# Token-side layer-1 products moved down in TensorE's order, in both batches

## The chip, the cores and the metric

The kernel runs on all 8 cores of one Trainium2 chip. Each core has two of the sixteen batch rows, and all cores run the same program with no exchange between them. The metric is the device time of the slowest core, in microseconds, as the median of several runs. The engines are TensorE (PE; PEld is its weight load), VectorE (DVE), ScalarE (ACT), GpSimd (POOL) and SyncE (SP, which here only issues DMAs); each works through its own list of instructions in order, and semaphores tie the lists together.

## What is computed

The reference is four residual blocks in a row: a causal attention without biases, a feed-forward, an attention with biases and layer-norm scales, and the same feed-forward again. The feed-forward is the part that the change touches:

```python
x = x + attn_a(layernorm(x)); x = x + ffn(layernorm(x))
x = x + attn_b(layernorm(x)); x = x + ffn(layernorm(x))

def coupling_net(h):                      # 128 -> 128 -> 64 -> 32 -> 1 per token
    h = gelu(h @ w1 + b1); h = gelu(h @ w2 + b2); h = gelu(h @ w3 + b3)
    return sigmoid(h @ w4 + b4)

def ffn(x):
    gf = global_net(x.mean(axis=1))       # a gate per batch row, three small layers
    out = x
    for _ in range(3):
        tf = coupling_net(out)
        coupling = 0.1 + adaptive_range * (0.7 * gf + 0.3 * tf - 0.5) * 2.0
        out = out + coupling * twist(out) # twist swaps quarters of a token, with signs
    return out
```

## The kernel before

Each core holds its two batch rows (256 tokens of 128 features each) in SBUF throughout. The program has two passes, p = 0 (causal attention, then feed-forward) and p = 1 (attention with biases, then feed-forward). Within a pass the attention goes over 2 x 4 units of four heads; the feed-forward of the pass's first row (batch 0 here) starts while the second row (batch 1) still ends its attention.

Every engine's order is written out by hand in the function `run`. TensorE's order of the feed-forward is `feed_forward(p)` (L1160 to L1199), called once for each pass; what follows it stands at L1220 to L1265. The steps themselves are in `feed_forward_steps`, and each takes a batch b and, where it is repeated, the cycle k:

- `layer1(b)` (L730) multiplies the transposed tokens by w1 for the first cycle. `layer1_tokens(b)` (L737) computes the token-side products: the tokens times w1 and times the twisted w1, side by side, 2 products of 256 columns, each in two records. The later cycles never multiply by w1 again: because each cycle changes a token by a factor per token times its twist, VectorE gets the next layer-1 input from these two products with a scale for each token.
- VectorE does that in `copy_w` (L854, copies half of the products out of PSUM), `scale_w` (L859), `offset` (L848, from the gate), `prepare_u` (L868) and `next_u` (L877). TensorE then transposes the new state in `turn_u` (L744).
- `layer2` (L767), `layer3` (L773) and `layer4` (L781) each wait on ScalarE's function of the layer before: `gelu1` (L815), `gelu2` (L820), `gelu3` (L825). `tanh_tokens` (L830) follows layer 4, and `token_coupling` (L894) on VectorE uses it.
- `gate_layer(b, 0..2)` (L754, L757, L760) is the small net of the gate, each layer behind ScalarE's `gate_activation` (L801, L803, L806). In a row's first cycle layer 4 also waits for the last of these (L780), since its result lies in the same PSUM bank.
- `busy(bank, n)` (L223) issues n products of zeros that nothing reads; they keep TensorE occupied.
- In the first row's first cycle the attention of the second row is finished in between: `turn_o` (L426) transposes its output, VectorE divides by the sums (`normalise`, L618 to L627), `turn_y` (L434) and `project` (L441) follow, and `add_residual` (L636) adds it to X, from which batch 1's normalisation and its feed-forward start.

In pass 0 VectorE does batch 0's final update and GpSimd batch 1's; in pass 1 GpSimd does batch 0's (L966 to L991) and VectorE batch 1's.

Of the kernel before, what the change touches and what calls it, by code (L numbers as in the profile page):

```python
# [1018 lines left out]
def run(nc, S, block, pre, ln, att, ffs, out):  # L1019
# [27 lines left out]
    def _(pe):  # L1047
# [112 lines left out]
        def feed_forward(p):  # L1160

            ff, B = ffs[p], NB * p + 1
            att.times_v(B, G - 1)
            ff.layer1(0)
            ff.gate_layer(0, 0)
            ff.layer2(0, 0)
            ff.gate_layer(0, 1)
            att.turn_o(B)
            ff.layer1_tokens(0)
            ff.layer3(0, 0)  # L1170
            ff.gate_layer(0, 2)
            att.turn_y(B)
            ff.layer4(0, 0)
            att.project(B)
            ff.turn_u(0, 1)
            busy(0, 1)
            busy(0, 1)
            ff.layer2(0, 1)
            busy(0, 2)
            ff.layer3(0, 1)  # L1180
            busy(0, 2)
            ff.turn(1)
            ff.layer4(0, 1)
            busy(0, 2)
            ff.layer1(1)
            ff.turn_u(0, 2)
            ff.gate_layer(1, 0)
            ff.layer1_tokens(1)
            ff.layer2(0, 2)
            ff.layer2(1, 0)  # L1190
            ff.gate_layer(1, 1)
            busy(0, 1)
            ff.layer3(0, 2)
            ff.layer3(1, 0)
            ff.gate_layer(1, 2)
            busy(0, 1)
            ff.layer4(0, 2)
            ff.layer4(1, 0)
            busy(0, 5)  # L1199
# [15 lines left out]
        for u in range(2, UNITS - 2):  # L1215
            unit(0, u)
        last_units(0)
        feed_forward(0)

        busy(0, 9)  # L1220
# [27 lines left out]
        for u in range(2, UNITS - 2):  # L1248
            unit(1, u)
        last_units(1)  # L1250
        feed_forward(1)
        ffs[1].turn_u(1, 1)
        busy(0, 2)
# [431 lines left out]
```

How the kernel before makes its waits and increments, by code:

```python
def wait(eng, sem, value):  # L51
    if value > 0:
        eng.wait_ge(sem, value)
# [99 lines left out]
    def clear():  # L153
        pool, q = nc.gpsimd, nc.gpsimd
        q.memset(S["zeros_h"][:], 0.0).then_inc(S["busy_ready"], 1)
        q.memset(S["minus_half"][:], -0.5)
        q.memset(S["max_row"][:], 0.0).then_inc(S["zeroed"], 1)
        pool.wait_ge(S["zeroed"], 1)
        q.affine_select(out=S["max_row"][:], in_=S["max_row"][:], compare_op=ALU.not_equal, fill=1.0,
                        base=-SL, pattern=[[-DH, HG]], channel_multiplier=1).then_inc(S["max_rowed"], 1)
        q.memset(S["mw"][:], 0.0)
        q.memset(S["vx"][:], 0.0).then_inc(S["zeroed"], 1)
        pool.wait_ge(S["zeroed"], 2)
        for w in range(2):
            ones = S["vx"][:].rearrange("p a t (n e) -> p (a t n) e", e=VB)[:, :, 32 * w + DH:32 * w + DH + 1]
            last = q.memset(ones, 1.0)
        last.then_inc(S["wv_ones"], 1)
# [1 line left out]
    def max_rows(engine, groups):  # L170
        engine.wait_ge(S["max_rowed"], 1)
        for g in groups:
            dst, src = S["km"][SL:P, g, :, :], S["max_row"][SL:P, :].unsqueeze(2).broadcast_to([P - SL, HG, T])
            if engine is nc.scalar:
                last = nc.scalar.activation(dst, src, ACT.Identity)
            else:
                last = engine.tensor_copy(dst, src)
        last.then_inc(S["km_rows"], 1)
# [1 line left out]
    def high_parts(ph):  # L180
        act = nc.scalar
        act.wait_ge(S["w%s_in_sem" % ph], 16)
        for n, name in enumerate(("wq", "wk")):
```

## Time and profile before

| | |
|---|---|
| median of 3 runs | 162.78 us (161.93 to 163.53) |
| span of the profiled execution, slowest core (core 5) | 161.1 us |
| spans of the eight cores | 157.6 to 161.1 us |
| busy, PE / PEld / DVE / ACT / POOL | 88 / 54 / 72 / 57 / 40 % of the span |
| feed-forward of pass 0, of pass 1 | about 57 to 90 us, about 133 to 159 us |

The profile gives the span from the first to the last instruction; of the profiled execution nothing else is given, and the median of the runs is 1.68 us above this span. Times in a timeline are counted from the start of the span. A row merges neighbouring instructions of one line ("x4"): its start, then the time from the first one's start to the last one's end. What stands in brackets is how long the engine had been idle before it and what ended that; "issue" means that nothing which the profile shows was waited for.

### The profile page before, as it was taken

To read this page: it belongs to the slowest core of one execution; us is meant where nothing else is said; L and a number is where in the kernel's file an instruction comes from. 1 tells how busy PE (TensorE), PEld (TensorE's weight loads), DVE (VectorE), ACT (ScalarE), POOL (GpSimd) and SP (SyncE) were. 2 spreads that over 40 slices of the span, in tenths; PEclk is the share of its full clock that TensorE was granted. 3 is DMA by queue.
4 is the path that set the end of the run, shared out by engine and by line. 5 is a ranking of instruction groups with operands and counts; after the bars stand their busy time and mean duration, and the time that the engine had idled before them with its cause. 6 is when DMAs were issued, how large, how long until landed. Compare 5 with 4: busy or idle time off the path is not lost.

```text
span 161.1 us, 2797 instructions; the slowest of 8 cores (157.6 to 161.1 us)
## 1 busy us (share of the span) xinstructions
PE 141.5 (88%) x959; PEld 87.6 (54%) x959; DVE 116.6 (72%) x304; ACT 92.5 (57%) x221; POOL 65.0 (40%) x115
## 2 busy tenths in 40 slices
PE   6579997999999799899958995999999899989880
PEld 2146666677666455364534483777766545446230
DVE  5585968648865538898996889787996605975992
ACT  8235295868866744362552484787886694445230
POOL 7412046485635750503761533033370220189600
PEclk9978999999999999999995599999999999999999
DMA  5710000000000000000000000000000000000011
GB/s 89 222 78 0 0 4 0 2 0 8 0 0 4 0 0 0 0 4 0 0 2 0 0 0 0 4 0 0 2 4 0 0 4 0 2 0 0 5 32 33
DMA packets 1678, 2.01 MB, mean 12 GB/s; under 512 B 128, under 2 KB 1280, under 8 KB 1664
## 3 DMA queue, kind: packets, MB, share of 16 engines
q1 hardware_dynamic: 1664, 1.83, 4.2%
q8 instruction: 8, 0.13, 0.3%
q14 instruction: 6, 0.05, 0.1%
HBM read 1.57 MB, written 0.26 MB: 11 GB/s over the span
## 4 chain that ended last, share of the span: by engine, by line
PE 61%; DVE 18%; ACT 9%; issue 4%; DMA 3%; POOL 1%; SPq 1%; DVEq 0%
PE ps L362 8%; PE ps L223 7%; PE ps L413 7%; PE ps L394 6%; PE ps L375 5%; DVE rmax L570 4%; DMA const_in<-const 3%; ACT probs L495 3%; PE ps L737 2%; PE ps L335 2%; PE ps L391 2%; PE ps L767 2%; PE ps L331 2%; PE ps L773 2%; PE ps L332 2%
## 5 line engine op out<-in xcount | busy, mean ns | idle before, releaser
L570 DVE TENSOR_REDUCE rmax<-ps 128x2 f32<-128x512 f32 (+1 forms) x56 | 36.6, 687 | 10.1 <-PE ps L366 4.9
L495 ACT ACTIVATE probs<-ps 128x384 f32<-128x384 f32 (+1 forms) x64 | 33.3, 542 | 14.3 <-PE ps L391 7.5
L223 PE MATMUL ps<-zeros_h 128*128 128x512 bf16 x103 | 32.6, 424 | 1.4 <-POOL zeros_h L156 1.4
L647 POOL TENSOR_TENSOR km<-qk,const_in 96x512 fp32r<-96x512 f32 (+1 forms) x13 | 16.0, 1234 | 34.7 <-DVE qk L551 17.9
L362 PE MATMUL ps<-km,qk 96*128 96x512 f32 x56 | 23.5, 472 | 1.7 <-DVE qk L551 1.4
L257 POOL TENSOR_TENSOR rstd<-veps,minus_half 128x2 f32<-128x2 f32 x8 | 5.8, 722 | 35.9 <-DVE veps L252 35.8
L413 PE MATMUL ps<-probs,vx 128*32 128x256 f32 (+1 forms) x256 | 17.8, 358 | 1.0 <-DVE probs L586 1.0
L223 PEld LDWEIGHTS ps<-zeros_h 128*128 128x128 bf16 x103 | 9.3, 109 | 10.0 <-issue 5.4
L394 PE MATMUL ps<-qk,km 128*128 128x256 f32 x64 | 13.5, 307 | 0.7 <-ACT probs L495 0.7
L656 POOL TENSOR_SCALAR_AFFINE_SELECT probs<-probs 128x256 f32<-128x256 f32 x30 | 11.4, 405 | 6.5 <-ACT probs L495 6.4
L815 ACT ACTIVATE h<-ps,wf_in 128x256 f32<-128x256 f32 x12 | 5.6, 474 | 13.3 <-PE ps L744 10.5
L394 PEld LDWEIGHTS ps<-qk,km 128*128 128x128 f32 x64 | 9.9, 188 | 6.0 <-ACT probs L495 2.3
L362 PEld LDWEIGHTS ps<-km,qk 96*128 96x128 f32 x56 | 10.3, 197 | 4.4 <-DVE qk L551 1.9
L375 PE MATMUL ps<-const_in,mw 128*32 128x128 f32 x64 | 10.4, 288 | 1.9 <-DVE mw L578 1.8
L479 ACT ACTIVATE km<-qk,const_in 96x256 fp32r<-96x256 f32 x24 | 11.3, 503 | 0.8 <-DVE qk L549 0.6
L413 PEld LDWEIGHTS ps<-probs,vx 128*32 128x32 f32 x256 | 8.5, 109 | 5.7 <-issue 1.6
L390 PE MATMUL ps<-qk,km 128*128 128x128 f32 x32 | 9.7, 302 | 1.5 <-ACT probs L495 1.5
L391 PE MATMUL ps<-qk,km 128*128 128x256 f32 x32 | 10.1, 333 | 0.0
L549 DVE TENSOR_TENSOR qk<-ps,qk 32x256 fp32r<-32x256 f32 x16 | 6.7, 420 | 4.5 <-ACT qk L465 2.3
L486 ACT ACTIVATE qk<-ps 32x256 fp32r<-32x256 f32 x16 | 6.0, 377 | 6.2 <-PE ps L375 5.7
L551 DVE SCALAR_TENSOR_TENSOR qk<-ps,wb_in,qk 32x256 fp32r<-32x256 f32 x16 | 7.7, 479 | 1.7 <-ACT qk L467 1.3
L825 ACT ACTIVATE h<-ps,wf_in 64x128 f32<-64x128 f32 x12 | 4.1, 361 | 7.8 <-PE ps L773 7.7
(147 smaller groups left out, 283.8 us busy)
## 6 DMA issues: line engine op xcount, KB each, us to landing
wf_in<-weights_f SPq DMA_DIRECT2D x1, 436.0 KB, 6.3
wb_in<-weights_b SPq DMA_DIRECT2D x1, 389.0 KB, 6.7
X<-x_in SPq DMA_DIRECT2D x2, 128.0 KB, 4.1
wa_in<-weights_a SPq DMA_DIRECT2D x1, 256.0 KB, 4.3
y_out<-X SPq DMA_DIRECT2D x2, 128.0 KB, 1.9
const_in<-const SPq DMA_DIRECT2D x1, 194.5 KB, 5.4
```

The lines of the kernel that those rows point to most:

```text
L223: nc.tensor.matmul(S["ps"][0:rows, bank, :], S["zeros_h"][:, 0:rows], S["zeros_h"][:], start=True, stop=True)
L362: last = pe.matmul(m, qk[0:SL, g, 0, t * P:(t + 1) * P], km[0:SL, g, heads, 0:keys], start=True, stop=True)
L375: last = pe.matmul(TR[SL:P, t * P:(t + 1) * P], mw[:, u % 2, t, :], ident, start=True, stop=True)
L390: pe.matmul(s[:, T:3 * P], km[:, g, i, P:T], q[:, P:T], start=True, stop=True)
L391: last = pe.matmul(s[:, 0:T], km[:, g, i, 0:P], q, start=False, stop=True, skip_group_check=True)
L394: last = pe.matmul(s[:, c * T:(c + 1) * T], km[:, g, i, c * P:(c + 1) * P], q, start=True, stop=True)
L413: last = pe.matmul(O[32 * i:32 * i + 32, n * T + skip:(n + 1) * T], vx[:, b, c, col:col + 32], probs[:, u % 2, i, c * T:(c + 1) * T - skip ...
L479: last = act.activation(km[0:SL, g, i, :], qk[0:SL, g, 1, :].bitcast(F32), ACT.Copy, scale=S["const"]["head_rows"][0:SL, i:i + 1])
L495: act.activation(probs[:, u % 2, i, 0:cols], ST[i % 2][:, 0:cols], ACT.Exp, scale=scale).then_inc(S["ex"], 1)
L570: dve.reduce_max(rmax[:, u % 2, t, heads], MX[n % 3][:, 0:cols].rearrange("p (i k) -> p i k", k=keys), AX).then_inc(S["red"], 1)
L647: pool.tensor_tensor(km[0:SL, g, 0:n, :], qk[0:SL, g, 1, :].bitcast(F32).unsqueeze(1).broadcast_to([SL, n, T]), S["const"]["head_rows"][0: ...
L656: last = pool.affine_select(out=w, in_=w, compare_op=ALU.is_ge, fill=0.0, base=0, pattern=[[0, 2], [1, P]], channel_multiplier=-1)
```

## The change

Two calls move within `feed_forward(p)` on TensorE, in both passes. For batch 0, `layer3(0, 0)` goes ahead of `layer1_tokens(0)`. For batch 1, `layer1_tokens(1)` moves from behind the gate's first layer to behind both layer 2 calls and the gate's second layer. No other engine's list is changed.

```diff
             ff.gate_layer(0, 1)
             att.turn_o(B)
+            ff.layer3(0, 0)
             ff.layer1_tokens(0)
-            ff.layer3(0, 0)
             ff.gate_layer(0, 2)
             att.turn_y(B)
             ff.layer4(0, 0)
@@
             ff.layer1(1)
             ff.turn_u(0, 2)
             ff.gate_layer(1, 0)
-            ff.layer1_tokens(1)
             ff.layer2(0, 2)
             ff.layer2(1, 0)
             ff.gate_layer(1, 1)
+            ff.layer1_tokens(1)
             busy(0, 1)
             ff.layer3(0, 2)
             ff.layer3(1, 0)
```

## Rows read from the trace of the kernel before

**Rows 1.** The page: span, and the shares of the chain that ended last.

```profile
span 161.1 us, 2797 instructions; the slowest of 8 cores (157.6 to 161.1 us)
...
PE 61%; DVE 18%; ACT 9%; issue 4%; DMA 3%; POOL 1%; SPq 1%; DVEq 0%
```

**Rows 2.** Timeline of core 5, 58 to 61 us, TensorE and its weight loads.

```profile
58.88 0.66 PE L426 MATMUL ps<-const_in,os 128*128 128x128 f32 x4
...
59.37 1.03 PE L737 MATMUL ps<-wf_in,nT 128*128 128x256 f32 x4
...
60.33 0.19 PEld L773 LDWEIGHTS ps<-h,wf_in 128*64 128x64 f32 x2 [0.33 <-issue]
...
60.69 0.29 PEld L760 LDWEIGHTS ps<-gh,wf_in 32*128 32x128 f32 x2 [0.17 <-issue]
```

**Rows 3.** Timeline of core 5, 58 to 63 us, ScalarE and VectorE.

```profile
58.85 0.37 ACT L820 ACTIVATE h<-ps,wf_in 128x128 f32<-128x128 f32 x1 [0.40 <-PE ps L767]
...
60.44 0.42 DVE L854 COPY w<-ps 128x256 f32<-128x256 f32 x1
...
60.80 0.36 ACT L825 ACTIVATE h<-ps,wf_in 64x128 f32<-64x128 f32 x1 [1.45 <-PE ps L773]
60.90 0.35 DVE L859 TENSOR_SCALAR ws<-w,ar 128x256 f32<-128x256 f32 x1
...
61.11 0.26 ACT L806 ACTIVATE gate<-ps,gb 128x1 f32<-128x1 f32 x1
61.41 0.21 DVE L848 TENSOR_SCALAR off<-gate,ar 128x1 f32<-128x1 f32 x1 [0.15 <-ACT gate L806]
...
62.30 0.61 DVE L877 SCALAR_TENSOR_TENSOR u_stream<-ws,tht,us 128x128 f32<-128x128 f32 x2
```

**Rows 4.** The chain that ended last, in order of time (start, us, what).

```profile
63.23 0.34 DVE X L636
```

**Rows 5.** Timeline of core 5, 68 to 73 us, all engines.

```profile
68.33 0.84 ACT L815 ACTIVATE h<-ps,wf_in 128x256 f32<-128x256 f32 x2 [0.85 <-PE ps L730]
...
68.65 1.13 PE L737 MATMUL ps<-wf_in,nT 128*128 128x256 f32 x4
...
69.71 0.66 PE L767 MATMUL ps<-h,wf_in 128*64 128x128 f32 x8
...
70.19 0.63 ACT L820 ACTIVATE h<-ps,wf_in 128x128 f32<-128x128 f32 x2 [0.89 <-PE ps L767]
...
70.30 0.22 PE L757 MATMUL ps<-gh,wf_in 64*32 64x1 f32 x2
...
70.77 0.65 PE L773 MATMUL ps<-h,wf_in 128*64 128x128 f32 x4
...
72.69 0.29 DVE L894 TENSOR_SCALAR ct<-tht,ar,off 128x2 f32<-128x2 f32 x1 [0.41 <-ACT tht L830]
```

**Rows 6.** Timeline of core 5, 134 to 150 us, the second pass.

```profile
134.86 1.03 PE L737 MATMUL ps<-wf_in,nT 128*128 128x256 f32 x4
...
143.82 0.94 ACT L815 ACTIVATE h<-ps,wf_in 128x256 f32<-128x256 f32 x2 [0.85 <-PE ps L730]
...
145.44 0.66 PE L767 MATMUL ps<-h,wf_in 128*64 128x128 f32 x8
...
146.50 0.65 PE L773 MATMUL ps<-h,wf_in 128*64 128x128 f32 x4
...
148.70 0.72 POOL L980 TENSOR_TENSOR tw<-tw,N 128x256 f32<-128x256 f32 x1
148.71 1.59 DVE L877 SCALAR_TENSOR_TENSOR u_stream<-ws,tht,us 128x128 f32<-128x128 f32 x2
```

**Rows 7.** Busy time in stretches of core 5: stretch, PE, PEld, DVE, ACT, POOL, clock, DMA.

```profile
55.00:57.00 2.00, 1.02 (x28) 0.56 (x20) 0.69 (x1) 1.93 (x4) 2.00 (x5) 1.00 0.00 0
...
84.00:86.00 2.00, 0.83 (x2) 0.44 (x3) 1.23 (x3) 0.30 (x2) 1.19 (x2) 0.84 0.00 0
86.00:88.00 2.00, 2.00 (x6) 1.02 (x5) 1.35 (x3) 0.36 (x1) 0.00 (x0) 0.50 0.00 0
```

## The prediction

> **What bounds the kernel now.** I read the page first: span, then the chain that ended last [rows 1]. TensorE holds 61% of that chain and VectorE 18%, so a step issued later on TensorE can cost time, but only where TensorE is what the next engine waits for. So I went to the timeline of the two stretches that the diff touches, in each of the two passes of the feed-forward block, and read there who waits last.
>
> First stretch, first batch, first pass [rows 2, 3]. TensorE runs without a pause from the turn of the attention output (L426, 58.88) through the token-side products (L737, 59.37), layer 3 (L773, 60.33) and the gate's last layer (L760, 60.69). Layer 3 waits for nothing but its place: its input, the second GELU (L820), ended at 58.85 + 0.37 = 59.22. On VectorE the copy of the token-side product (L854) starts at 60.44, 0.04 after the last product's end (59.37 + 1.03 = 60.40). Behind it stand, in order, the scaling (L859, 60.90) and the gate's offset (L848, 61.41). The offset idled 0.15 for the gate's tanh (L806, 61.11 + 0.26 = 61.37). So two paths meet at the offset, and the product's path is only 0.15 shorter. From there the chain stays on VectorE up to the residual [rows 4] that the second batch's normalisation is made of.
>
> Second stretch, third cycle of batch 0 and first cycle of batch 1 [rows 5]. The two first GELUs end at 68.33 + 0.84 = 69.17. TensorE, which could take its next step from 68.65 on, meanwhile does the token-side products (68.65), and starts layer 2 at 69.71. Then come the gate (70.30), one filler product, and layer 3 (70.77). At the end VectorE waits 0.41 for what layer 4 delivers (L894, 72.69), so here TensorE's order sets the end.
>
> **The change, first batch: layer 3 ahead of the token-side products.** The same instructions in another order; no wait, DMA or byte is added, and each keeps its semaphores.
>
> Layer 3's start: behind L426 instead of behind L737. A weight load for a narrower tile stands idle first: 0.33 behind the 256-column products, 0.17 behind 128-column ones [rows 2]. What of that TensorE loses: two records of layer 3 and the step to the gate take 60.69 - 60.33 = 0.36; four records of L426 and the step to L737, with no such idle, take 0.49, so two take 0.25, and the gap costs about 0.12. Layer 3 then starts at 59.37 + 0.12 = 59.49, which is 0.84 earlier than now. The products start 0.36 behind it, at 59.85, or 0.48 later than now. The gate's layer follows 0.96 later (60.33 - 59.37), at 60.81: 0.12 later.
>
> What is early gains nothing. The third GELU (L825) goes from 60.80 to about 59.95, but the next thing on ScalarE is the gate's tanh, which needs L760; it moves with the gate from 61.11 to 61.23. Layer 4 needs both (its output bank is the gate's own), so it does not come earlier.
>
> What is late is VectorE: the copy starts at 60.44 + 0.48 = 60.92, the scaling 0.46 behind it at 61.38, ending at 61.73, and the offset, in order behind it, at about 61.74 instead of 61.41. The tanh, now ending at 61.49, is no longer what it waits for. **Term 1: +0.33.** Queued behind it are the preparation of the next token state, the residual and the statistics of batch 1 [rows 4]; the residual is on the chain, so it passes on whole. Bounds: with no gap the copy is 0.36 late and the offset 0.21; with the whole 0.33 idle in the gap, 0.54. I take 0.33, as the 128-column row is the nearer one.
>
> The Trainium skill ("TensorE: Matmul & The Clock Gate", section "What happens when you issue a matmul") says that TensorE can pull a weight load ahead of running products, while products stay in program order. By that rule layer 3's load would hide under L426 and term 1 would be 0.21. The trace shows loads that do stand idle, 0.33 and 0.17 [rows 2], so I keep the row. The second half of the rule the trace bears out: no product overtakes another here.
>
> The second pass has the same sequence 134.86 - 59.37 = 75.49 later [rows 6] (one more such place). **Term 2: +0.33**, same bounds.
>
> **Second batch: the products behind layer 2 and the gate's second layer.** Removed: the products ahead of layer 2. Layer 2 then waits for the GELUs, at 69.17 + 0.04 (the step from one engine to the next, as from 61.37 to 61.41 above) = 69.21, which is 0.50 earlier, not the 1.06 that the products take now, since half of them lay under the GELUs' wait. Added: the products between gate and filler. The gate comes 70.30 - 69.71 = 0.59 behind layer 2, at 69.80. From the gate over the filler to layer 3 it takes 70.77 - 70.30 = 0.47 today; with the products in between 0.96 more (59.37 to 60.33 in [rows 2]; the second batch's took 68.65 to 69.71, 1.06, and with no gap behind them some 0.87), so layer 3 is at 69.80 + 0.47 + 0.96 = 71.23 against 70.77. Could the products hide here as well? Layer 3's input, the second GELU, today starts 0.48 behind layer 2 and takes less than 0.63 for two [rows 5]: it is ready by about 70.1, so the cover is some 0.15 to 0.3 and the products are 0.96. **Term 3: +0.46**, bounds 0.37 and 0.56. Layer 3 is followed by gate, filler, layer 4 on TensorE, and VectorE's 0.41 of idleness shows that it passes on whole. The copy of batch 1's products (L854) needs them by about 71.5 on a VectorE that is busy with batch 0's update; they end before, so nothing is late there.
>
> In the second pass [rows 6] the GELUs end at 143.82 + 0.94 = 144.76, layer 2 can start at 144.80 instead of 145.44, and layer 3 at 144.80 + 0.59 + 0.47 + 0.96 = 146.82 against 146.50, 0.32 late (0.23 to 0.42). But here GpSimd does batch 0's update, and VectorE's next state (L877, 148.71) takes 1.59 for two that take 0.61 in the first stretch [rows 3]: it is held up beside GpSimd's instructions. GpSimd's L980 runs from 148.70 to 149.42. A VectorE instruction that comes at 149.03 still comes while it runs, and I expect it to end where it ends now. **Term 4: 0**, bounds 0 and 0.42: zero if the end follows GpSimd, all of it if VectorE is only slowed.
>
> **Sum**: 0.33 + 0.33 + 0.46 + 0 = +1.12, on a span of 161.1: 162.2. The runs' median of 162.78 lies 1.68 above this span; I take that as constant, so **163.9**, or 0.7% slower. The bounds add up to +0.79 (163.6) and +2.06 (164.8).
>
> **Rivals.**
> A. Faster: the products hide in the gaps that other engines leave. Then layer 3 in the second stretch would follow its GELU: 69.21 + 0.48 + 0.37 + 0.04 = 70.10, or 0.67 earlier, and likewise some 0.7 in the second pass; time 162.78 - 1.4 = 161.4. It decides if the time from the gate's layer to the GELU's end is at least the products' 0.96; the rows give at most 0.3. For it speaks that the products' result is needed late in the first pass. Chance 0.07.
> B. It does nothing that reaches the end: the offset's delay is lost beside the 0.15 that it waits today, and GpSimd or a filler takes up the rest. The 14 fillers between the passes could be such a cover, but VectorE's state is late by as much as they are. Then only a part of term 3 stays: about +0.2, 163.0. Chance 0.15.
> C. Slower by the clock: in the second stretch TensorE will now idle from about 68.65 to 69.21. In this trace the granted clock went down to 0.50, the 1.2 GHz level, in 86 to 88, after a stretch in which TensorE was busy 0.83 of 2.00 [rows 7]. If it did so at 70, TensorE's part of the next stretches, about 2.0 of every 2.0, would take twice as long; over one such stretch that is at most 1.0 more, over two 2.0; I take 1.5, so 165.4. Against it: from 55 to 57 TensorE was busy only 1.02 of 2.00 and the clock stayed at 1.00 [rows 7]. The Trainium skill's page on TensorE (section "The HAM clock gate") has idleness throttling the engine to its lower level, the rule that speaks against any change that opens a pause here; the trace agrees for 86 and not for 55. Chance 0.10.
> D. The forecast, with its own range of 163.6 to 164.8: chance 0.68. Within it, all of term 4 passing on gives 164.2 to 164.3.
>
> **How the numbers follow.** The likeliest case gives 163.9. Runs of before spread from 161.93 to 163.53. B is inside 162.4 to 165.0, C mostly outside, A outside, and a little of D by the spread of runs: that leaves about 2 in 10 out. Faster by over 1% (under 161.2; 1% is about what a measurement of this kernel can tell from no change): A by the spread of runs, 0.05. Slower by over 1% (over 164.4): C and the upper part of D, 0.10 + 0.15 = 0.25. Within 1%: 0.70.
>
> **What would show it.** Term 1: L773 right behind L426 with L825 some 0.8 earlier, yet L806 and layer 4 no earlier, and L848 directly behind L859 with no wait for the tanh. If layer 4 came earlier, term 1 is wrong. Term 3: L767 about 0.5 earlier relative to L730, and L773 about 0.5 later; if L773 waited for ACT L820 instead of its place, rival A holds. Term 4: the ends of L877 in the second pass at the same distance from GpSimd's L980 and L981. Clock: 1.00 throughout 57 to 76 and 133 to 152; a lower figure means C. The prediction is wrong most simply if the products turn out to cost TensorE less than 0.96 once nothing narrower follows them.

## The result and the profile after

The changed kernel takes 164.16 us (median of 6 runs, 163.88 to 164.51), beside 162.80 us for the kernel before (6 runs). The ratio is 1.0085 with a 95% interval of 1.0057 to 1.0113: slower by 0.9 to 1.8 us, clear of no change. The profiled execution has a span of 162.4 us on its slowest core, core 2 (159.7 to 162.4 us over the cores).

Core 2 comes to the feed-forward 0.81 us later than core 5 did in the rows of before, for reasons ahead of the change, so times are compared from a common start. For the first stretch that is L426, at 58.88 in [rows 2] and at 59.69 here. First the timeline of core 2 of the changed kernel, TensorE and its weight loads:

```profile
59.69 0.66 PE L426 MATMUL ps<-const_in,os 128*128 128x128 f32 x4
...
60.27 0.19 PEld L773 LDWEIGHTS ps<-h,wf_in 128*64 128x64 f32 x2 [0.17 <-issue]
...
60.63 0.73 PEld L737 LDWEIGHTS ps<-wf_in,nT 128*128 128x128 f32 x4 [0.17 <-issue]
60.64 1.13 PE L737 MATMUL ps<-wf_in,nT 128*128 128x256 f32 x4
...
61.70 0.29 PEld L760 LDWEIGHTS ps<-gh,wf_in 32*128 32x128 f32 x2 [0.33 <-issue]
```

Layer 3 now starts 0.58 behind L426 (before: 60.33 - 58.88 = 1.45), the token-side products 0.95 (before 0.49), and the gate's last layer 2.01 (before 1.81). The same stretch on ScalarE and VectorE:

```profile
60.74 0.36 ACT L825 ACTIVATE h<-ps,wf_in 64x128 f32<-64x128 f32 x1 [0.58 <-PE ps L773]
...
61.80 0.42 DVE L854 COPY w<-ps 128x256 f32<-128x256 f32 x1 [0.61 <-PE ps L737]
...
62.11 0.26 ACT L806 ACTIVATE gate<-ps,gb 128x1 f32<-128x1 f32 x1 [1.01 <-PE ps L760]
62.27 0.35 DVE L859 TENSOR_SCALAR ws<-w,ar 128x256 f32<-128x256 f32 x1
...
62.53 0.21 DVE L848 TENSOR_SCALAR off<-gate,ar 128x1 f32<-128x1 f32 x1
```

The third GELU (L825) is 0.87 earlier than in [rows 3], and ScalarE then idles 1.01 for the gate. VectorE idles 0.61 for the products (L854), and the offset (L848) no longer shows an idle time: it stands directly behind the scaling, 2.84 behind L426 instead of 2.53, so 0.31 late. The chain that ended last passes through exactly these rows (start, us, what):

```profile
60.34 0.36 PE ps L773 x2
60.71 1.07 PE ps L737 x4
61.78 0.02 issue
61.80 0.44 DVE w L854
62.24 0.02 issue
62.27 0.35 DVE ws L859
62.62 0.14 DVE off L848
```

The second stretch of pass 0, counted from batch 1's L730 (67.62 before, 68.75 here), timeline of core 2:

```profile
69.45 0.84 ACT L815 ACTIVATE h<-ps,wf_in 128x256 f32<-128x256 f32 x2 [0.85 <-PE ps L730]
...
70.34 0.66 PE L767 MATMUL ps<-h,wf_in 128*64 128x128 f32 x8 [0.50 <-ACT h L815]
...
70.93 0.22 PE L757 MATMUL ps<-gh,wf_in 64*32 64x1 f32 x2
...
71.08 1.13 PE L737 MATMUL ps<-wf_in,nT 128*128 128x256 f32 x4
...
72.05 0.38 PE L223 MATMUL ps<-zeros_h 128*128 128x512 bf16 x1
...
72.36 0.65 PE L773 MATMUL ps<-h,wf_in 128*64 128x128 f32 x4
...
74.28 0.29 DVE L894 TENSOR_SCALAR ct<-tht,ar,off 128x2 f32<-128x2 f32 x1 [0.88 <-ACT tht L830]
```

Layer 2 starts 1.59 behind L730 (before, [rows 5], 2.09) and idles 0.50 for the GELUs. Layer 3 starts 3.61 behind it (before 3.15) and VectorE's L894 5.53 (before 5.07): 0.46 late at both.

The same in pass 1, timeline of core 2, where batch 1's L730 starts at 144.50 (143.11 before):

```profile
148.22 0.65 PE L773 MATMUL ps<-h,wf_in 128*64 128x128 f32 x4
...
150.04 0.73 POOL L980 TENSOR_TENSOR tw<-tw,N 128x256 f32<-128x256 f32 x1
...
150.43 1.22 DVE L877 SCALAR_TENSOR_TENSOR u_stream<-ws,tht,us 128x128 f32<-128x128 f32 x2
```

Layer 3 is 3.72 behind L730 (before 3.39) and L877 starts 5.93 behind it (before 5.60), both 0.33 late. But L877 takes 1.22 where it took 1.59 [rows 6], and ends 7.15 behind L730 where it ended 7.19. The whole delay is gone there.

**Stretches.** These differences are the same on all cores, so the whole program can be cut into stretches by the starts of rows in the timelines of all eight cores. A runs from batch 0's L730 to batch 1's in pass 0, B from there to the first turn of the next attention's input (L307), C to batch 0's L730 in pass 1, D is the same as A in pass 1, and E runs from batch 1's L730 there to the start of the last update (L937). A, B, D and E agree over the eight cores of a profile within 0.03 us, but for the one case named below; the table gives their medians, and the sum against before.

```
kernel          A      B      D      E      A+B+D+E against before   C on the eight cores
before          10.52  9.45   10.52  15.13                          54.02 to 55.56
changed         10.84  9.92   10.84  15.09  +1.07                   54.06 to 55.05
b0_only         10.84  9.45   10.84  15.13  +0.64                   54.97 to 55.54
b1_only         10.52  9.92   10.52  15.09  +0.43                   54.05 to 55.01
b1_pass1        10.52  9.45   10.52  15.08  -0.05                   53.71 to 55.53
no_filler       10.84  9.70   10.84  15.08  +0.84                   54.06 to 55.04
b0_gate_first   11.14  9.45   11.15  15.13  +1.25                   54.05 to 55.01
before_hold     10.52  9.45   10.52  15.00  -0.13                   53.72 to 55.04
b1_p1_hold      10.52  9.45   10.52  15.32  +0.19                   54.05 to 55.51
split_b1        10.52  9.32   10.52  14.80  -0.46                   53.70 to 55.50
split_both      10.33  9.32   10.56  14.79  -0.62                   53.71 to 55.54
split_best      10.34  9.32   10.52  14.80  -0.64                   53.71 to 55.52
```

C, and the time up to the first L730 (54.7 to 57.9 us over all these profiles), differ between cores of one execution by far more than any step of the change. They go into the timed figure, of the slowest core, and that is why a ratio is here a coarser witness than the stretches.

### The profile page after: what moved, and what is told of

The parts are those of the page before. It is cut to its first block, busy times and chain, and to the rows that moved or that the text cites. A ratio compares the mean times of both kernels' runs of the same rounds, so it can differ in the third digit from the quotient of the medians.

```text
span 162.4 us, 2788 instructions; the slowest of 8 cores (159.7 to 162.4 us)
## 1 busy us (share of the span) xinstructions
PE 139.5 (86%) x950; PEld 88.1 (54%) x959; DVE 116.1 (71%) x304; ACT 92.9 (57%) x221; POOL 64.9 (40%) x115
## 2 busy tenths in 40 slices
DMA packets 1678, 2.01 MB, mean 12 GB/s; under 512 B 128, under 2 KB 1280, under 8 KB 1664
## 4 chain that ended last, share of the span: by engine, by line
PE 57%; DVE 21%; ACT 10%; issue 4%; DMA 3%; POOL 1%; SPq 1%; DVEq 0%
PE ps L362 7%; PE ps L413 7%; PE ps L223 7%; PE ps L394 5%; DVE rmax L570 5%; PE ps L375 4%; DMA const_in<-const 3%; ACT probs L495 3%; PE ps L737 3%; ACT h L815 3%; PE ps L767 2%; PE ps L391 2%; PE ps L331 2%; PE ps L332 2%; PE ps L335 2%
## 5 line engine op out<-in xcount | busy, mean ns | idle before, releaser
L223 PE MATMUL ps<-zeros_h 128*128 128x512 bf16 x96 | 30.2, 418 | 2.1 <-POOL zeros_h L156 1.4
L394 PE MATMUL ps<-qk,km 128*128 128x256 f32 x64 | 14.2, 321 | 0.7 <-ACT probs L495 0.7
L394 PEld LDWEIGHTS ps<-qk,km 128*128 128x128 f32 x64 | 11.0, 203 | 6.0 <-issue 2.5
L391 PE MATMUL ps<-qk,km 128*128 128x256 f32 x32 | 10.0, 333 | 0.0
L825 ACT ACTIVATE h<-ps,wf_in 64x128 f32<-64x128 f32 x12 | 4.1, 361 | 7.5 <-PE ps L773 7.5
```

The source lines that it names most:

```text
L223: nc.tensor.matmul(S["ps"][0:rows, bank, :], S["zeros_h"][:, 0:rows], S["zeros_h"][:], start=True, stop=True)
L391: last = pe.matmul(s[:, 0:T], km[:, g, i, 0:P], q, start=False, stop=True, skip_group_check=True)
L394: last = pe.matmul(s[:, c * T:(c + 1) * T], km[:, g, i, c * P:(c + 1) * P], q, start=True, stop=True)
```

## The experiments

The edits are shown against the kernel before, unless the text says otherwise.

**Each half alone.** Only batch 0's half:

```diff
             att.turn_o(B)
-            ff.layer1_tokens(0)
             ff.layer3(0, 0)
+            ff.layer1_tokens(0)
             ff.gate_layer(0, 2)
```

> Only batch 0's half of the change: layer 3 ahead of the token-side products, batch 1 as before. Theory (the copy of the products is late on VectorE, 0.31 to 0.32 in each pass, and nothing gains): about +0.63 us over before, and within the trace VectorE's offset L848 some 0.3 later behind the layer-1 product L730 of batch 0, in both passes. Rival (the delay is lost beside other waits, and all of the +1.36 is batch 1's): 0.

Measured: ratio 1.0023 (0.9994 to 1.0052), 163.17 us. The stretches A and D are 0.32 longer each, B and E as before: +0.64. The interval holds that (1.0039) and, just, no change, so the ratio alone decides nothing. The stretches do.

Only batch 1's half:

```diff
             ff.gate_layer(1, 0)
-            ff.layer1_tokens(1)
             ff.layer2(0, 2)
             ff.layer2(1, 0)
             ff.gate_layer(1, 1)
+            ff.layer1_tokens(1)
             busy(0, 1)
```

> Only batch 1's half: token-side products behind layer 2 and the gate's second layer, batch 0 as before. Theory: +0.46 from pass 0 and about 0 from pass 1, so +0.4 to +0.5 us. Rival (pass 1 pays as well): 0.46 + 0.33 = +0.8. Rival (the first batch's half is the whole cause): 0.

Measured: ratio 1.0019 (0.9993 to 1.0044), 163.11 us. B is 0.47 longer, E 0.04 shorter, A and D unchanged: +0.43. The two halves add up to the whole: 0.64 + 0.43 = 1.07. The rivals that put all of it on one half fall.

**Batch 1's half in pass 1 alone.** The same two moves under `if p == 1`.

> Batch 1's half in pass 1 alone, everything else as before. Theory (VectorE's next state L877 ends when GpSimd's instructions let it, whenever it starts under them): 0.0 us; L773 0.33 late behind batch 1's L730, but the GELU L815 after L877 at the same distance as before. Rival (the delay passes on to the end): +0.33.

Measured: ratio 0.9993 (0.9967 to 1.0019). E is 15.08 against 15.13, though layer 3 is as late in it as in the changed kernel. The delay does not reach the end.

**Who takes it up in pass 1.** If it is GpSimd's instructions over L877, the delay must come back when they are taken from there. The base holds GpSimd until L877 is done; the second kernel adds batch 1's half in pass 1.

```diff
         pool.wait_ge(dstep[b], coupled[b, 1])
         q.tensor_tensor(tn, t, c1, ALU.mult)
         pool_done(q.tensor_tensor(n, n, c1, ALU.mult), 5)
+        if p == 1:
+            after(pool, ur, 1, 2, 4)
         q.tensor_tensor(t, t, n, ALU.subtract)
```

> The kernel before, but in pass 1 GpSimd waits, ahead of the subtraction L980, until VectorE has made batch 1's second state (L877), so that L877 runs with GpSimd still. It is the base for the next run. Theory of the hold-up: L877 takes 0.61 for two instead of 1.59, so the GELU after it comes about 0.9 earlier; GpSimd's four last instructions then run some 0.7 later and fall on VectorE's later ones, which may give part of it back: between -0.9 and 0.

> Batch 1's half of the change in pass 1 alone, with GpSimd held as in the run before_hold. Theory (without GpSimd's instructions over L877 the cover is gone): L877 ends 0.33 later behind batch 1's layer-1 product L730 than in before_hold, and the time is about 0.3 above before_hold's. Rival (VectorE or the fillers absorb it in another way): equal to before_hold.

Measured: before_hold 0.9982 (0.9954 to 1.0010), b1_p1_hold 0.9992 (0.9962 to 1.0022), both against before. The stretch E is 15.00 in the one and 15.32 in the other: 0.32 of delay, which the kernel without the hold loses. Timeline of core 0 of b1_p1_hold:

```profile
147.80 0.61 DVE L877 SCALAR_TENSOR_TENSOR u_stream<-ws,tht,us 128x128 f32<-128x128 f32 x2
...
148.56 0.76 POOL L982 TENSOR_TENSOR tw<-tw,N 128x256 f32<-128x256 f32 x1 [1.22 <-DVE u_stream L877]
```

With GpSimd still, L877 takes 0.61 for two and passes its delay on. So the cover in the changed kernel was GpSimd's pair of instructions. The hold itself gains only 0.13, at the low end of what was expected: GpSimd's late instructions now lie over later ones of VectorE, of which L885 takes 0.57 in place of 0.17.

**The filler behind the products.** The changed kernel without `busy(0, 1)` between `layer1_tokens(1)` and `layer3(0, 2)`.

> The changed kernel without the one filler product between batch 1's token-side products and layer 3, in both passes. If TensorE's order is what layer 3 waits for: layer 3 comes 0.3 earlier than in the changed kernel (the filler costs 0.22 to 0.32), VectorE's L894 too, in pass 0; nothing in pass 1. So about +1.0 over before instead of +1.3. If layer 3 waits for ScalarE: no change, +1.3. If the lost filler costs clock: slower than the changed kernel.

Measured: ratio 1.0041 (1.0017 to 1.0065), 163.62 us. B is 9.70 against 9.92: the filler costs 0.22, less than the 0.3 expected, and layer 3 does wait for TensorE's order and not for ScalarE. Timeline of core 3, where the filler is gone:

```profile
70.80 1.13 PE L737 MATMUL ps<-wf_in,nT 128*128 128x256 f32 x4
71.86 0.65 PE L773 MATMUL ps<-h,wf_in 128*64 128x128 f32 x4
```

Layer 3 stands 1.06 behind the products' start; in the changed kernel, with the filler, 72.36 - 71.08 = 1.28. The filler comes 72.05 - 71.08 = 0.97 behind the products' start and layer 3 0.31 behind the filler; without it layer 3 comes 0.09 later behind the products than the filler did, so 0.09 of the 0.31 is not saved.

**Which path sets the offset in the first stretch.** In the changed kernel both the products' copy (0.55 later than before) and the gate's last layer (0.20 later) are late ahead of VectorE's offset. Putting the gate first parts them:

```diff
             att.turn_o(B)
-            ff.layer1_tokens(0)
             ff.layer3(0, 0)
             ff.gate_layer(0, 2)
+            ff.layer1_tokens(0)
             att.turn_y(B)
```

> Batch 0 only: layer 3, then the gate's last layer, and only then the token-side products; batch 1 as before. It parts the two paths that meet at VectorE's offset L848. Theory (the copy of the products ends last): the gate's tanh L806 comes some 0.8 earlier than in before, the products 0.3 later than in the changed kernel, and the offset 0.6 later than in before, in each pass: +1.2 us. Rival (the gate's last layer, 0.2 late in the changed kernel, is what sets the offset): the offset is earlier than in before, and the time falls.

Measured: ratio 1.0096 (1.0064 to 1.0128), 164.34 us. Timeline of core 3:

```profile
58.68 0.66 PE L426 MATMUL ps<-const_in,os 128*128 128x128 f32 x4
...
59.93 1.13 PE L737 MATMUL ps<-wf_in,nT 128*128 128x256 f32 x4
60.04 0.26 ACT L806 ACTIVATE gate<-ps,gb 128x1 f32<-128x1 f32 x1
61.10 0.42 DVE L854 COPY w<-ps 128x256 f32<-128x256 f32 x1 [0.92 <-PE ps L737]
...
61.83 0.21 DVE L848 TENSOR_SCALAR off<-gate,ar 128x1 f32<-128x1 f32 x1
```

The tanh is 1.36 behind L426, 0.87 earlier than before, and the offset 3.15, 0.62 later. The products set it; an early gate buys nothing. A and D are 11.14 and 11.15, +0.62 each, as expected. In 4 of the 16 stretches the length is 12.09 instead: there the granted clock fell. On core 3 it fell in pass 0 (busy time in stretches of 2 us: stretch, PE, PEld, DVE, ACT, POOL, clock, DMA):

```profile
61.00:63.00 2.00, 1.30 (x9) 0.86 (x7) 1.79 (x7) 0.57 (x2) 0.00 (x0) 1.00 0.00 0
63.00:65.00 2.00, 1.75 (x9) 0.72 (x10) 1.86 (x10) 0.70 (x2) 0.00 (x0) 0.89 0.00 0
65.00:67.00 2.00, 2.00 (x6) 0.65 (x5) 1.81 (x8) 0.50 (x2) 1.21 (x3) 0.50 0.00 0
```

TensorE stood idle 0.65 for L877 just ahead of 63.1, and from 65 to 67 it ran at the lower level of 1.2 GHz. Core 0, with the same order and the same idle time of 0.65, kept 1.00 throughout that stretch. All 16 stretches have this idle time (0.65 to 0.66), so it alone does not tell which of them lose the clock. One such fall costs 12.09 - 11.14 = 0.95 here; in pass 1 some 0.5 of it comes back, as E is then 14.59.

**Can the products be hidden after all?** The gaps are real but shorter than both products together. So the two are parted: batch 1's first product stays under the GELUs' wait, its second replaces the filler.

```diff
-            ff.layer1_tokens(1)
+            ff.layer1_tokens(1, (0,))
             ff.layer2(0, 2)
             ff.layer2(1, 0)
             ff.gate_layer(1, 1)
-            busy(0, 1)
+            ff.layer1_tokens(1, (1,))
             ff.layer3(0, 2)
```

> Batch 1's two token-side products split: the first where before has both (it fits under the wait for the GELUs, 0.5), the second behind the gate's second layer in place of the filler. Batch 0 as before. Theory: layer 2 0.5 earlier, layer 3 about 0.25 to 0.3 earlier than in before (69.21 + 0.59 + 0.15 + 0.5 = 70.45 against 70.77), so -0.3 us from pass 0 and 0 from pass 1. Rival (any product behind layer 2 costs as in the change): slower, +0.2 or more.

Measured: ratio 0.9954 (0.9929 to 0.9979), 162.50 us. B is 0.13 shorter, half of what was expected, since each product holds TensorE for 0.63 up to the next step instead of 0.5: behind the first, layer 2 starts 1.65 behind L730 and not 1.59, and the second puts 0.13 more ahead of layer 3. E is 0.33 shorter, where 0 was expected. Timeline of core 6, pass 1, batch 1's L730 at 143.05:

```profile
148.53 1.09 DVE L878 SCALAR_TENSOR_TENSOR u_stream<-ws,tht,us 128x128 f32<-128x128 f32 x2
...
148.59 0.88 POOL L981 TENSOR_TENSOR tw<-tw,N 128x256 f32<-128x256 f32 x1
```

(These lines of code stand one lower than in the kernel before.) L877 starts 5.48 behind L730, only 0.12 earlier than before, but 0.06 ahead of GpSimd's subtraction instead of 0.01 behind it [rows 6]. Now GpSimd's instruction grows, from 0.72 to 0.88, and only the second of the two of L877 is held up: the pair ends 6.57 behind L730 instead of 7.19. Of these 0.62 the stretch E keeps 0.33.

> As split_b1, and batch 0's products split too: the first under the wait for the first GELU (TensorE idles 0.36 there), the second where before has both. Theory: layer 2 about 0.1 late, then layer 3, the gate and the copy some 0.35 to 0.4 earlier than in before, of which VectorE's division (it ends where it does now) leaves about 0.2 for the offset, in each pass: -0.7 us with batch 1's. Rival (the first product delays layer 2 by as much as it saves): equal to split_b1.

Batch 0's products are parted as well, the first behind `gate_layer(0, 0)`, the second where both were. Measured: ratio 0.9973 (0.9951 to 0.9996). A is 0.19 shorter as expected; D is 0.04 longer, as VectorE's division there has one step more and ends later.

> The products split as in split_b1 for batch 1, and as in split_both for batch 0 in pass 0 alone (in pass 1 VectorE's division, one step longer there, took that gain away). From the stretches of the two runs: 0.19 + 0.13 + 0.34 = -0.66 us against before, ratio 0.996. Rival (the stretches between, with another granted clock, take it back): 1.0.

Measured: 0.9992 (0.9971 to 1.0013). The stretches are as expected, -0.64, the time is not: no change.

> split_b1 once more, beside its own runs of before. Its stretches add up to -0.13 - 0.34 = -0.47 us, ratio 0.997; it was first timed at 0.9954. Theory: an interval that holds 0.997 and lies below 1. Rival (the first timing was the luck of the stretches between, since split_best with the same two places came out at 0.9992): an interval that holds 1.

Measured: 1.0004 (0.9974 to 1.0033), 162.97 us against 163.06. The second timing does not repeat the first. The stretches are the same as in the first (9.32, 14.80), C is 53.70 to 55.49. A gain of about 0.5 us in these stretches is seen in every profile. By the timed figure, of the slowest core, the interval lay below 1 in two of the four timings with this split (the first of split_b1, and split_both, which was not timed again) and held 1 in the other two, so no version has been shown faster than the kernel before. The mean span of the eight cores, worked out from the spans listed for every run, varies less: against the runs of before it was shorter by 0.50 (95% interval 0.20 either way) and 0.27 (0.21) in the two timings of split_b1, by 0.28 (0.22) in split_both and by 0.27 (0.24) in split_best. So the average core does gain, in the last two by less than the 0.62 and 0.64 of the stretches; where the rest goes was not located.

**The change once more.**

> The changed kernel once more, in more rounds. The stretches of its trace add up to 0.31 + 0.47 + 0.32 - 0.04 = +1.06 us over before; its first timing gave +1.36. Theory (the four places are the whole change): the ratio's interval holds 1.0065. Rival (something outside the two stretches costs 0.3 more, such as the granted clock between the passes): again 1.008 or more.

Measured: ratio 1.0075 (1.0052 to 1.0099), 163.88 us against 162.92. Its interval holds 1.0065 and so does the first one's; but it also holds the rival's 1.008, so the ratio does not part the two. The mean span of the eight cores was 1.36 longer (0.24 either way) than in the runs of before, 0.29 above what the stretches add up to, so a cost outside the four stretches is not excluded. On one of its cores C was 56.86, more than in any other profile, with two falls of the granted clock (0.50 from 86 to 90 and 0.59 from 98 to 102) where each of the other cores has one of the two; whether the order makes such falls more frequent is left open.

## Why the prediction was right or wrong

**What bounds the kernel, and the sum.** 163.9 was predicted, +1.12. The runs gave 164.16 and 163.88; the ratios of 1.0085 and 1.0075 are +1.4 and +1.2 on 162.8, and the stretches +1.07. What lies between the stretches' sum and the ratios is within the ratios' intervals. By the mean span of the cores in the second timing (+1.36, 0.24 either way) a little more than the stretches was lost; where was not located.

**Term 1 and 2 (+0.33 each): 0.32 each.** The size is right, and the path is the one named: L854 late, L859, L848 without its wait for the tanh, the third GELU 0.87 early for nothing; b0_gate_first shows that the products set the offset. Inside the term two sizes were off and cancelled. The products behind layer 3 take 1.06 up to the gate's load instead of 0.96: the four records take 1.13 here, and not 1.03 as behind L426; so the gate was 0.20 late where 0.12 was predicted, and the copy 0.55 where 0.48 was. On the other side the offset does not wait for the scaling to end: it starts 0.26 behind the scaling's start, not 0.36. So in the kernel before the products' path could have had the offset at 60.90 + 0.26 = 61.16, which is 0.25 ahead of its 61.41 and not the 0.15 that the prediction read. That 0.55 - 0.25 and 0.48 - 0.15 come out within 0.03 of each other is luck.

The 0.12 for the gap ahead of layer 3 was 0.09 (0.58 instead of 0.49 behind L426). The Trainium skill ("TensorE: Matmul & The Clock Gate", section "What happens when you issue a matmul") says that TensorE can pull weight loads ahead of running products. In this trace both loads concerned, L773's behind L426 and L737's behind layer 3, stood idle 0.17 and started with their own products (60.27 and 60.27, 60.63 and 60.64); nothing was pulled ahead there. In the kernel before, L737's load behind L426, with tiles of the same size, did start ahead, by 0.10 (59.37 in [rows 2] against 59.27):

```profile
59.27 0.73 PEld L737 LDWEIGHTS ps<-wf_in,nT 128*128 128x128 f32 x4
```

**Term 3 (+0.46): 0.46 at layer 3 and at L894, 0.47 over B.** Layer 2 came 0.50 earlier, as worked out, and the way from the gate's second layer to layer 3 became 0.96 longer (72.36 - 70.93 = 1.43, before 0.47), as worked out too. Inside that way the sizes were others: without the filler the products alone take 1.06 up to layer 3 and not 0.96, and the filler behind them is worth 0.22, as no_filler shows, while the 0.47 taken from the kernel before held 0.47 - 0.15 = 0.32 for it (0.15 is the step from the gate to what follows it).

**Term 4 (0, bounds 0 and 0.42): -0.04.** Layer 3 and L877 came 0.33 late, as worked out, and the end did not move. The expected reason holds: with GpSimd held back the same 0.32 passes on. The second of L877's two instructions starts just behind the end of GpSimd's L980 in both kernels; in the chain it starts at 149.50 before (L980 ends at 148.70 + 0.72 = 149.42) and here, by the chain of core 2, 0.07 behind 150.04 + 0.73 = 150.77. The pair then ends behind GpSimd's next instruction, L981, at the same distance in both: at 148.71 + 1.59 = 150.30 before, 0.14 behind L981's end, and at 150.43 + 1.22 = 151.65 here, 0.15 behind. L981 on the timeline of core 5 of the kernel before, then on that of core 2 of the changed one, and the chain of the latter:

```profile
149.39 0.77 POOL L981 TENSOR_TENSOR base<-base,tN 128x256 f32<-128x256 f32 x1
```

```profile
150.73 0.77 POOL L981 TENSOR_TENSOR base<-base,tN 128x256 f32<-128x256 f32 x1
```

```profile
150.43 0.09 DVE u_stream L877
150.52 0.32 issue
150.84 0.82 DVE u_stream L877
```

The Trainium skill ("SBUF — State Buffer", section "Who interferes with whom") says that VectorE and GpSimd share one pair of SBUF ports, and that whoever starts first keeps it for its whole instruction. The trace agrees: whichever of the two was first by a few hundredths, the other's instruction grew (L877 in the kernel before, 1.59 for two instead of 0.61; GpSimd's in split_b1, 0.88 instead of 0.72). A full stop up to the other's end it does not show: in the kernel before, the first of L877 starts 0.01 behind L980, and the second already starts 0.08 behind L980's end (149.50 against 149.42), while two of them take 0.61 unhindered.

**The rivals.** A (the products hide) falls: with both products behind layer 2 only part of them is covered. B (nothing reaches the end) is right for term 4 alone, and its cover is GpSimd and not the fillers. C (the clock) did not happen in the changed kernel. Busy time in stretches of its core 2:

```profile
66.00:69.00 3.00, 2.40 (x11) 1.09 (x12) 2.51 (x10) 0.99 (x4) 1.93 (x5) 1.00 0.00 0
69.00:72.00 3.00, 2.50 (x20) 1.81 (x20) 2.93 (x11) 1.73 (x6) 0.00 (x0) 1.00 0.03 5
72.00:76.00 4.00, 3.84 (x21) 2.21 (x21) 2.98 (x12) 1.27 (x5) 0.00 (x0) 1.00 0.00 0
```

In another order and another stretch it did happen: with the gate first, in four of the sixteen stretches A and D, at 0.95 a time and not the 1.5 that C took. So the rival was a real one, though no run shows it in the stretch for which it was put.

## What to carry to other kernels

Work that lies partly under a wait is not free to move: here 0.50 of the products' 1.06 lay under the GELUs' wait, and behind layer 2 they put 0.96 on the path, where the prediction's estimate of a cover was at most 0.3. Ask of a step that gets earlier what else its reader waits for: layer 3 came 0.87 earlier, and layer 4 behind it still waited for the gate. When effects are below what the timing resolves, cut the trace at fixed instructions on all cores: stretches that agree within 0.03 us decide what ratios with intervals of 0.5% cannot.

## What the runs showed of the hardware that was not expected

- Four records of 256 columns took 1.03 behind a product with a tile of the same size (L737 behind L426, [rows 2]) and 1.13 behind one with another tile (behind L773, L754, L757 or L760).
- Whether two instructions of VectorE that read two SBUF inputs start 0.01 behind or 0.06 ahead of a GpSimd instruction of 0.72 decided about 0.33 us (E 15.13 against 14.80): a start that was 0.12 earlier made the pair end 0.62 earlier, and gained nearly three times the 0.12 in E.
- The granted clock fell in some cores and not in others of one execution with the same order: in b0_gate_first in 4 of 16 stretches, with 0.95 us lost each time, though all 16 have the same idle time of 0.65 ahead. In the changed kernel, with an idle time of 0.50 ahead of layer 2, none of the four stretches was longer on any core of its two profiles.
